# Sine blocks of 3, 4, 5 and 4 tiles on ScalarE in place of five blocks, with the first field's copy and first norm moved among the third block's envelopes

## The chip, the core and the metric

The kernel runs on one core of one Trainium2 chip. The metric is the device time of one execution in microseconds (us), the median of several runs. TensorE is written PE, VectorE DVE, ScalarE ACT, GpSimd POOL and SyncE, which issues the DMAs, SP. Each engine works through its own list of instructions in order, and waits at an instruction until the semaphores that it names have reached their values.

## What is computed

A small language-model tower over 4 sequences of 512 tokens, width 64. It has three parts: a token field, a two-way selective state-space layer with norms, and a routed feed-forward layer. The change is in the first:

```
for s in range(4):                                   # scales
    width = abs_w * multiscale_widths[s] + 1e-05
    z = xd / width[..., None]                        # xd: position minus the token's centre
    basis = exp(-0.5 * z * z) * cos(phase[..., None] + 2 * pi * z)
    basis_total += basis * (amp_scale[..., None] * scale_weights[s] ** 2)
semantic_field = einsum('bsp,bsd->bpd', basis_total, amps)
h = semantic_field
h = h + attn(layernorm(h))                           # two scans over the width of 64, forward and back
h = h + ffn(layernorm(h))                            # only the best half of the tokens
```

## The kernel before

**Tiles.** The tokens are cut into 16 tiles of 128 (`TILES`), four for each of the four sequences; a tile holds 128 tokens by 4 scales by 512 positions. For each tile j there is a fixed chain over four engines:

- DVE `prepare(j)`: the distances `xd` (L960), four phases in whole numbers `turn` (L974, one for each scale), from tile 3 on the square `xd2` (L980), and a shift of `turn` (L982).
- ACT `envelope(j)`: four exponentials `env<-xd2` (L1046), one for each scale.
- ACT `wave(j)`: one sine over all four scales, `turn<-turn` (L1054).
- DVE `multiply(j)`: `env<-env,turn` over all four scales (L965).
- PE field of tile j: four matrix products `bank<-env,amps` (L747), each shown as two MATMULs, so eight to a tile. The four tiles of a sequence add up in one bank; ACT `field_out(b)` copies it to `h1` (L1058).

**Rings.** `env` has 6 buffers, `turn` 6, `xd2` 5. So `envelope(j)` waits for the field product of tile j-6, `prepare(j)` for the multiply of tile j-6, and its square for the envelope of tile j-5:

```
if j >= RE:
    ac.wait_ge(s_field, j - RE + 1)
```

**Order.** Each engine's order is written out by hand. `TOKEN_ORDER` is ACT's and `DVE_ORDER` is DVE's. ACT needs another function table for sines than for exponentials, so the envelopes and the sines come in blocks, with an `ACT_TABLE_LOAD` at each change (L1204 for exponentials, L1053 for sines). PE takes the tiles in order; the amplitudes `amps` that the field product reads come from DVE's job `amplitudes`, which needs `ctx_exp` from ACT's job `context`.

**Early slots.** Between the tiles of sequences 2 to 4 the first steps of the state-space layer are run for sequences 0 and 1, numbered by slot: slot 0 is PE's centring of the first norm, slot 1 ACT's two evacuations of it (L1078, L1079), slot 3 ACT's logarithm and exponential for it (L1068, L1082), after which POOL multiplies (`xn`, L1253); slots 5 to 11 are projections on PE with ACT's Silu (L1092), Softplus (L1102), and two copies, and POOL's product `dtx` (L1258); slots 11 to 16 are the norm and projections of sequence 1. `SLOTS_PE` sets behind which tile PE runs each slot (slot 0 behind tile 4, slots 1 and 2 behind tile 5, 3 to 6 behind tile 6, 7 to 10 behind tile 7), and it is the same in both kernels.

**The scan stage.** After `multiply(15)` DVE begins 128 steps of a product (L941) and a scan (L955); ACT makes one decay (L1186) for each, POOL one read-out (L1294), PE the sums (L735). Its first product waits for `multiply(15)`.

Of the kernel before, what the change touches and what calls it, by code (L numbers as in the profile page):

```python
# [36 lines left out]
TILES = BATCH * ST  # L37
# [132 lines left out]
def run(kind, *tiles):  # L170

    return [(kind, t) for t in tiles]
# [6 lines left out]
    + run("square", 2) + run("envelope", 2) + run("amp_exponent", 0)  # L179
    + run("hidden1", 0, 1, 2, 3) + run("wave", 0, 1, 2) + run("hidden2", 0, 1, 2, 3)  # L180
    + run("exp_table", 1) + run("envelope", 3, 4) + run("logit_rows", 0) + run("envelope", 5) + run("context", 0)
    + run("wave", 3, 4, 5)
    + run("exp_table", 2) + run("envelope", 6, 7, 8) + run("wave", 6, 7, 8) + run("field_out", 0)
    + run("exp_table", 3) + run("envelope", 9) + run("slot", 1) + run("envelope", 10) + run("slot", 3) + run("envelope", 11)
    + run("wave", 9, 10, 11) + run("slot", 7, 10, 11) + run("field_out", 1)
    + run("envelope", 12, 13) + run("slot", 12) + run("envelope", 14) + run("slot", 14) + run("envelope", 15)
    + run("wave", 12, 13, 14, 15) + run("field_out", 2))

DVE_ORDER = (
    run("prepare", 0, 1) + run("constants", 0) + run("prepare", 2, 3, 4, 5) + run("multiply", 0, 1, 2)  # L190
    + run("prepare", 6) + run("amplitudes", 0)
    + [job for j in range(7, TILES) for job in (("multiply", j - 4), ("prepare", j))]
    + run("multiply", 12, 13, 14, 15))

SLOTS_PE = {4: range(0, 1), 5: range(1, 3), 6: range(3, 7), 7: range(7, 11), 8: range(11, 12), 9: range(12, 14),
# [43 lines left out]
def build(nc, ids, w64, w128, pos, const, out):  # L239
    with ExitStack() as ctx:  # L240
# [768 lines left out]
        def _(ac):  # L1009
# [39 lines left out]
            def wave(j):  # L1049

                ac.wait_ge(s_turn, j + 1)
                if j % 3 == 0 and j < TILES - 1:
                    nc.scalar.preload_act_table_set("silu_and_others")  # L1053
                act(turn[:, j % RT, :, :], turn[:, j % RT, :, :].bitcast(I32), ACT.Sin, scale=TWO_PI / 2.0 ** 32).then_inc(s_sin, 1)  # L1054

# [154 lines left out]
            def slot(s):  # L1210
                for name, v in early([s]):
                    small(name, v)

            ac.wait_ge(s_w64_in, 16)
            jobs = {"hidden1": hidden1, "hidden2": hidden2, "square": square, "exp_table": exp_table, "logit_rows": logit_copy,
                    "envelope": envelope, "wave": wave, "context": context, "amp_exponent": amp_exponent,
                    "field_out": field_out, "slot": slot}
            for kind, t in TOKEN_ORDER:
# [170 lines left out]
```

## Time and profile before

| | us |
|---|---|
| median of 3 runs | 395.53 (394.35 to 396.29) |
| the profiled execution | 395.71 |
| its span in the trace | 392.5 |

What lies around the span is the difference, 3.2 us. The profile gives, for each engine, when each instruction started, how long it took, and what ended the idle time before it. Times in the rows are counted from the start of the span. In a row of the timeline, `x4` means four instructions merged, with the time from the first's start to the last's end.

### The profile page before, as it was taken

To read this page: it belongs to the slowest core of one execution; us is meant where nothing else is said; L and a number is where in the kernel's file an instruction comes from. 1 tells how busy PE (TensorE), PEld (TensorE's weight loads), DVE (VectorE), ACT (ScalarE), POOL (GpSimd) and SP (SyncE) were. 2 spreads that over 40 slices of the span, in tenths; PEclk is the share of its full clock that TensorE was granted. 3 is DMA by queue.
4 is the path that set the end of the run, shared out by engine and by line. 5 is a ranking of instruction groups with operands and counts; after the bars stand their busy time and mean duration, and the time that the engine had idled before them with its cause. 6 is when DMAs were issued, how large, how long until landed. Compare 5 with 4: busy or idle time off the path is not lost. (4 is left out here: it accounts for less than half of the span.)

```text
span 392.5 us, 3833 instructions
## 1 busy us (share of the span) xinstructions
PE 312.3 (80%) x955; PEld 89.3 (23%) x956; DVE 360.6 (92%) x487; ACT 305.3 (78%) x406; POOL 213.6 (54%) x173
## 2 busy tenths in 40 slices
PE   0869649777998999989788689759697787888874
PEld 0423223222322322212212112112121121313221
DVE  2999999999995998999999999999999999799854
ACT  2399996799889758797896895997983979788550
POOL 6000000004411177778888778679689799789520
PEclk9998958968998999999999999887998899999999
DMA  8300000000008328556165274183183174100000
GB/s 282 115 2 0 0 1 0 0 2 0 1 0 171 83 67 183 127 113 169 46 143 139 49 157 125 42 177 104 42 193 96 35 146 141 36 13 0 13 14 14
DMA packets 16501, 29.81 MB, mean 76 GB/s; under 512 B 3232, under 2 KB 3232, under 8 KB 16224
## 3 DMA queue, kind: packets, MB, share of 16 engines
q1 hardware_dynamic: 16480, 29.58, 31.0%
q8 instruction: 7, 0.11, 0.1%
q14 instruction: 14, 0.11, 0.1%
HBM read 3.88 MB, written 0.52 MB: 11 GB/s over the span
## 5 line engine op out<-in xcount | busy, mean ns | idle before, releaser
L955 DVE TENSOR_TENSOR_SCAN turn<-bank,turn 128x512 f32<-128x512 f32 x128 | 154.5, 1209 | 4.9 <-ACT bank L1186 4.9
L1186 ACT ACTIVATE bank<-xd,neg_A 128x512 f32<-128x512 f32 x112 | 75.0, 684 | 27.5 <-DVE turn L955 27.1
L1294 POOL TENSOR_TENSOR env<-turn,env 128x512 f32<-128x512 f32 x63 | 79.4, 1273 | 12.0 <-DVE turn L955 7.6
L747 PE MATMUL bank<-env,amps 128*64 128x512 f32 x128 | 61.4, 633 | 5.6 <-DVE amps L870 5.6
L941 DVE TENSOR_TENSOR turn<-bank,amps 128x512 f32<-128x512 f32 x96 | 63.5, 663 | 0.4 <-PE bank L715 0.3
L1253 POOL TENSOR_TENSOR xn<-hot,first_split 64x512 f32<-64x512 f32 x4 | 10.2, 2562 | 91.2 <-ACT first_split L1082 91.2
L1294 POOL TENSOR_TENSOR turn<-turn,amps 128x512 f32<-128x512 f32 x32 | 40.6, 1271 | 34.5 <-DVE turn L955 30.9
L1046 ACT ACTIVATE env<-xd,neg_half 128x512 f32<-128x512 f32 x64 | 40.7, 712 | 7.3 <-DVE xd L980 3.7
L1294 POOL TENSOR_TENSOR turn<-turn,env 128x512 f32<-128x512 f32 x32 | 40.6, 1271 | 10.2 <-DVE turn L955 5.5
L965 DVE TENSOR_TENSOR env<-env,turn 128x2048 f32<-128x2048 f32 x16 | 36.1, 2284 | 4.8 <-ACT turn L1054 4.8
L609 PE MATMUL bank<-env,w_sb 128*128 128x512 f32 (+1 forms) x50 | 27.9, 667 | 14.7 <-ACT env L1092 7.7
L735 PE MATMUL bank<-turn,const_sb 128*32 128x512 f32 x128 | 34.1, 613 | 6.2 <-POOL turn L1294 6.2
L715 PE MATMUL bank<-hid,const_sb 128*128 128x512 f32 x64 | 36.4, 650 | 0.6 <-DVE turn L941 0.6
L735 PE MATMUL bank<-env,const_sb 128*32 128x512 f32 x128 | 30.5, 648 | 3.6 <-POOL env L1294 2.9
L974 DVE TENSOR_SCALAR turn<-xd,turn_w,phase 128x512 int32<-128x512 f32 x64 | 30.6, 543 | 0.6
L609 PE MATMUL bank<-xn,w_sb 128*128 128x512 f32 x40 | 23.1, 687 | 8.0 <-POOL xn L1253 5.1
L1054 ACT ACTIVATE turn<-turn 128x2048 f32<-128x2048 int32 x16 | 29.4, 1900 | 0.1
L747 PEld LDWEIGHTS bank<-env,amps 128*64 128x64 f32 x128 | 18.2, 146 | 48.8 <-issue 42.9
L941 DVE TENSOR_TENSOR turn<-bank,first_rest 128x512 f32<-128x512 f32 x32 | 21.2, 664 | 0.0
L982 DVE TENSOR_SCALAR turn<-turn 128x2048 int32<-128x2048 int32 x16 | 19.5, 1220 | 0.1
L715 PEld LDWEIGHTS bank<-hid,const_sb 128*128 128x128 f32 x64 | 9.7, 191 | 29.2 <-issue 13.4
L609 PEld LDWEIGHTS bank<-env,w_sb 128*128 128x128 f32 (+1 forms) x50 | 8.4, 189 | 32.4 <-ACT env L1092 14.5
(189 smaller groups left out, 452.1 us busy)
## 6 DMA issues: line engine op xcount, KB each, us to landing
env<-hid SPq DMA_DIRECT2D x96, 64.0 KB, 2.0
xd<-turn SPq DMA_DIRECT2D x24, 256.0 KB, 4.7
amps<-turn SPq DMA_DIRECT2D x24, 256.0 KB, 4.7
amps<-hid SPq DMA_DIRECT2D x32, 64.0 KB, 2.7
first_rest<-turn SPq DMA_DIRECT2D x8, 256.0 KB, 4.7
ids_sb<-ids SPq DMA_DIRECT2D x1, 1024.0 KB, 7.8
pos_sb<-pos SPq DMA_DIRECT2D x1, 1024.0 KB, 12.3
xd<-first_rest SPq DMA_DIRECT2D x4, 256.0 KB, 4.8
```

The costliest lines, as they stand in the source:

```text
L609: last = mm(shared[k % 2][0:rows, 0:rhs.shape[-1]], lhsT, rhs, start=i == 0, stop=i == len(pairs) - 1)
L715: mm(b_rep[k % 2][:, :], sel[:, m, :], Bt[:, v % 2, :], start=True, stop=True).then_inc(s_brep, 1)
L735: mm(y_ps[32 * g:32 * g + 32, :], ssum, hc[c % RH], start=False, stop=m == M - 1, tile_position=(0, 32 * g)).then_inc(s_ysum, 1)
L747: last = mm(field_ps[b % 2][0:D, :], amps[:, j, s, :], env[:, j % RE, s, :], start=t == 0 and s == 0, stop=t == ST - 1 and s == SCALES - 1)
L941: v_.tensor_tensor(drive[c % RC], b_rep[(M * v + m) % 2][:, :], dx_rep[k % RQ], ALU.mult).then_inc(s_drive, 1)
L955: v_.tensor_tensor_scan(state[c % RS], decay[c % RD][:, :], drive[c % RC], 0.0, ALU.mult, ALU.add).then_inc(s_state, 1)
L965: v_.tensor_tensor(env[:, j % RE, :, :], env[:, j % RE, :, :], turn[:, j % RT, :, :], ALU.mult).then_inc(s_wave, 1)
L974: last = v_.tensor_scalar(fixed[:, s, :], xd[:, j % RD2, :], turn_w[:, j, s:s + 1], phase[:, j:j + 1], ALU.mult, ALU.add)
L1046: last = act(env[:, j % RE, s, :], xd2[:, j % RX, :], ACT.Exp, scale=neg_half[:, j, s:s + 1])
L1054: act(turn[:, j % RT, :, :], turn[:, j % RT, :, :].bitcast(I32), ACT.Sin, scale=TWO_PI / 2.0 ** 32).then_inc(s_sin, 1)
L1186: act(decay[c % RD][:, :], dt_rep[k % RP], ACT.Exp, scale=neg_A[:, v // BATCH, p:p + 1]).then_inc(s_decay, 1)
L1294: tt(hc[c % RH], state[c % RS], c_rep[k % RW], ALU.mult).then_inc(s_hc, 1)
```

## The change

Three lists are edited; no instruction of the computation is added or taken away except one pair of table loads.

```diff
-    + run("wave", 3, 4, 5)
-    + run("exp_table", 2) + run("envelope", 6, 7, 8) + run("wave", 6, 7, 8) + run("field_out", 0)
-    + run("exp_table", 3) + run("envelope", 9) + run("slot", 1) + run("envelope", 10) + run("slot", 3) + run("envelope", 11)
-    + run("wave", 9, 10, 11) + run("slot", 7, 10, 11) + run("field_out", 1)
+    + run("envelope", 6) + run("wave", 3, 4, 5, 6)
+    + run("exp_table", 2) + run("envelope", 7, 8) + run("field_out", 0) + run("envelope", 9) + run("slot", 1)
+    + run("envelope", 10) + run("slot", 3) + run("envelope", 11)
+    + run("wave", 7, 8, 9, 10, 11) + run("slot", 7, 10, 11) + run("field_out", 1)
...
+WAVES = (0, 3, 7, 12)
...
-    + [job for j in range(7, TILES) for job in (("multiply", j - 4), ("prepare", j))]
+    + [job for j in range(7, 11) for job in (("multiply", j - 4), ("prepare", j))]
+    + [job for j in range(11, TILES) for job in (("prepare", j), ("multiply", j - 4))]
...
-                if j % 3 == 0 and j < TILES - 1:
+                if j in WAVES:
                     nc.scalar.preload_act_table_set("silu_and_others")
```

The new file has three lines more ahead of the functions, so each line number below is three higher in it.

ACT, from the end of `context` (its last instruction is the copy of `neg_A`) to the first sines of the block that ends with tile 11. Before:

```order
L1197 ACTIVATE neg_A<-neg_A 128x32
L1053 ACT_TABLE_LOAD
L1054 ACTIVATE turn<-turn 128x2048 x3
L1204 ACT_TABLE_LOAD
L1046 ACTIVATE env<-xd2,neg_half 128x512 x12
L1053 ACT_TABLE_LOAD
L1054 ACTIVATE turn<-turn 128x2048 x3
L1058 ACTIVATE h1<-bank4 64x512
L1204 ACT_TABLE_LOAD
L1046 ACTIVATE env<-xd2,neg_half 128x512 x4
L1078 ACTIVATE hot<-bank6 64x512
```

The same place now:

```order
L1200 ACTIVATE neg_A<-neg_A 128x32
L1049 ACTIVATE env<-xd2,neg_half 128x512 x4
L1056 ACT_TABLE_LOAD
L1057 ACTIVATE turn<-turn 128x2048 x4
L1207 ACT_TABLE_LOAD
L1049 ACTIVATE env<-xd2,neg_half 128x512 x8
L1061 ACTIVATE h1<-bank4 64x512
L1049 ACTIVATE env<-xd2,neg_half 128x512 x4
L1081 ACTIVATE hot<-bank6 64x512
```

The four exponentials of tile 6 moved ahead of the sines of tiles 3 to 5, the sine of tile 6 joined these, and the copy `h1` of the first field moved from behind the sines of tiles 6 to 8 to between the envelopes of tiles 8 and 9. The sines of tiles 7 and 8 are now in the block of tiles 9 to 11.

DVE, from `multiply(6)` on. Before:

```order
L965 TENSOR_TENSOR env<-env,turn 128x2048
L960 TENSOR_SCALAR xd<-pos_sb,center 128x512
L974 TENSOR_SCALAR turn<-xd,turn_w,phase 128x512 x4
L980 TENSOR_TENSOR xd2<-xd 128x512
L982 TENSOR_SCALAR turn<-turn 128x2048
L965 TENSOR_TENSOR env<-env,turn 128x2048
```

The same place now:

```order
L968 TENSOR_TENSOR env<-env,turn 128x2048
L963 TENSOR_SCALAR xd<-pos_sb,center 128x512
L977 TENSOR_SCALAR turn<-xd,turn_w,phase 128x512 x4
L983 TENSOR_TENSOR xd2<-xd 128x512
L985 TENSOR_SCALAR turn<-turn 128x2048
L963 TENSOR_SCALAR xd<-pos_sb,center 128x512
L977 TENSOR_SCALAR turn<-xd,turn_w,phase 128x512 x4
L983 TENSOR_TENSOR xd2<-xd 128x512
L985 TENSOR_SCALAR turn<-turn 128x2048
L968 TENSOR_TENSOR env<-env,turn 128x2048
```

Behind `prepare(10)` now comes `prepare(11)` and only then `multiply(7)`; from there to the end each preparation stands ahead of a multiply that stood ahead of it. At the end of the list four multiplies (of tiles 12 to 15) followed the last preparation, and now five do (tiles 11 to 15).

## Rows read from the trace of the kernel before

**Rows 1.** Busy time by stage (PE, PEld, DVE, ACT, POOL), granted clock, DMA

```profile
59.00:132.00 73.00, 63.08 (x128) 18.86 (x127) 67.89 (x77) 64.42 (x77) 12.17 (x3) 0.89 0.15 33
132.00:368.00 236.00, 198.78 (x607) 50.55 (x607) 229.00 (x271) 187.64 (x262) 191.45 (x156) 0.96 0.42 98
```

**Rows 2.** DVE's waits over the span: total us, times, longest us

```profile
DVE turn L955 <- ACT bank L1186: 4.9, 5, 2.1
DVE env L965 <- ACT turn L1054: 4.8, 1, 4.8
```

**Rows 3.** ACT in order of time, from context on: start, us, instruction, idle before

```profile
51.92 0.23 ACT L1197 ACTIVATE neg_A<-neg_A 128x32 f32<-128x32 f32 x1
52.18 1.28 ACT L1053 ACT_TABLE_LOAD   x1
53.47 5.51 ACT L1054 ACTIVATE turn<-turn 128x2048 f32<-128x2048 int32 x3
...
62.74 2.56 ACT L1046 ACTIVATE env<-xd,neg_half 128x512 f32<-128x512 f32 x4 [2.46 <-PE bank L747]
66.17 2.56 ACT L1046 ACTIVATE env<-xd,neg_half 128x512 f32<-128x512 f32 x4 [0.87 <-PE bank L747]
```

**Rows 4.** PE in order of time, the first field products

```profile
56.50 19.87 PE L747 MATMUL bank<-env,amps 128*64 128x512 f32 x40 [5.56 <-DVE amps L870]
81.24 1.97 PE L609 MATMUL bank<-h,const_sb 128*64 128x512 f32 x2 [4.87 <-ACT h L1058]
```

**Rows 5.** Busy time by engine and granted clock (0.50 here), the same columns as rows 1

```profile
56.00:60.00 4.00, 3.50 (x5) 1.01 (x6) 4.00 (x5) 3.98 (x3) 0.00 (x0) 0.50 0.00 0
```

**Rows 6.** DVE in order of time, amplitudes to multiply of tile 4

```profile
55.22 4.63 DVE L870 TENSOR_TENSOR amps<-loc,ctx_w 128x1024 f32<-128x1024 f32 x4
59.77 2.28 DVE L965 TENSOR_TENSOR env<-env,turn 128x2048 f32<-128x2048 f32 x1
61.97 0.48 DVE L960 TENSOR_SCALAR xd<-pos_sb,center 128x512 f32<-128x512 f32 x1
...
64.32 0.68 DVE L980 TENSOR_TENSOR xd<-xd 128x512 f32<-128x512 f32 x1
64.92 1.22 DVE L982 TENSOR_SCALAR turn<-turn 128x2048 int32<-128x2048 int32 x1
66.06 2.28 DVE L965 TENSOR_TENSOR env<-env,turn 128x2048 f32<-128x2048 f32 x1
```

**Rows 7.** ACT in order of time, last envelope and sines

```profile
117.35 2.56 ACT L1046 ACTIVATE env<-xd,neg_half 128x512 f32<-128x512 f32 x4 [1.09 <-DVE xd L980]
...
121.22 7.31 ACT L1054 ACTIVATE turn<-turn 128x2048 f32<-128x2048 int32 x4
```

**Rows 8.** DVE in order of time, last square to first product of the scans

```profile
116.63 0.69 DVE L980 TENSOR_TENSOR xd<-xd 128x512 f32<-128x512 f32 x1
117.23 1.22 DVE L982 TENSOR_SCALAR turn<-turn 128x2048 int32<-128x2048 int32 x1
123.24 8.90 DVE L965 TENSOR_TENSOR env<-env,turn 128x2048 f32<-128x2048 f32 x4 [4.78 <-ACT turn L1054]
132.17 1.89 DVE L941 TENSOR_TENSOR turn<-bank,amps 128x512 f32<-128x512 f32 x3
```

**Rows 9.** ACT in order of time, slot 3, and from Silu to Softplus

```profile
88.72 0.68 ACT L1068 ACTIVATE first_split<-bank,const_sb 64x512 f32<-64x512 f32 x1 [0.24 <-PE bank L609]
89.43 0.63 ACT L1082 ACTIVATE first_split<-first_split 64x512 f32<-64x512 f32 x1
...
99.47 1.25 ACT L1092 ACTIVATE loc<-bank,w_sb 128x512 f32<-128x512 f32 x2
...
102.97 0.69 ACT L1102 ACTIVATE first_rest<-bank,dt_b 128x512 f32<-128x512 f32 x1 [0.95 <-PE bank L609]
```

**Rows 10.** POOL in order of time, its second product of this stage

```profile
103.73 4.47 POOL L1258 TENSOR_TENSOR first_rest<-first_rest,loc 128x512 f32<-128x512 f32 x1 [9.12 <-ACT first_rest L1102]
```

**Rows 11.** DVE in order of time, a distance beside that product

```profile
106.98 1.50 DVE L960 TENSOR_SCALAR xd<-pos_sb,center 128x512 f32<-128x512 f32 x1
```

## The prediction

> **What bounds the kernel now.** I read the busy times by stage first. In the token stage (59 to 132 us) DVE is busy 67.89 of 73 us and ACT 64.42; in the scan stage DVE is busy 229.00 of 236 us [rows 1]. So DVE sets the end in both, and what delays its first product of the scans, at 132.17 us [rows 8], delays the end. The list of DVE's waits says how little it idles: 4.9 us in five pieces in the scans, and one wait of 4.8 us for a sine [rows 2]. That one stands at the end of the token stage: the last preparation ends at 118.45 (117.23 + 1.22) and the multiply of tile 12 begins at 123.24 [rows 8], because the envelope of tile 15, a table load and the sine of tile 12 stand between the last square (ready at 117.32) and it [rows 7]. So the chain "envelope, load, first sine, multiply" takes 123.24 - 117.35 = 5.89 us; from the square being ready it is 5.92, and DVE has only the shift, 1.13 us, to do meanwhile. I keep this chain as a unit, as it comes back below.
>
> Two more units, from DVE's timeline [rows 6]: a multiply takes its place for 61.97 - 59.77 = 2.20 us, a preparation for 66.06 - 61.97 = 4.09, together 6.29; inside a preparation the square is ready 65.00 - 61.97 = 3.03 after the start and the shift starts 2.95 after it.
>
> **What the change adds: a wait on ACT.** After context ACT is free at 52.15 (51.92 + 0.23) and begins a table load and three sines that end at 58.98 [rows 3]. In the changed list the envelope of tile 6 stands there instead. It reuses the buffer of tile 0 and so needs the field product of tile 0. In the trace of before this very instruction starts at 62.74, released by PE [rows 3]: it waited 2.46 us although the load, the sines and another load stood ahead of it. What it waits for cannot come earlier. PE begins the product at 56.50, released by the amplitudes [rows 4], which DVE writes in 4.63 us for four sequences from 55.22 [rows 6], the first at about 56.38 (a quarter of it); they need context, which is not moved. PE then needs 62.74 - 56.50 = 6.24 us, at a granted clock of 0.50 [rows 5], the 1.2 GHz level; the next tile takes 66.17 - 62.74 = 3.43 [rows 3]. Nothing ahead of this in PE's or DVE's list is changed. So ACT stands idle from 52.15 to 62.74, 10.59 us, and what is queued behind it are the sines of tiles 3 to 6. Those are awaited at once: DVE reaches the multiply of tile 3 at 59.77 [rows 6]. With the unit of 5.89 it now starts at 62.74 + 5.89 = 68.63. **First wait of DVE: 8.86 us.**
>
> **The second wait.** From there DVE does four pairs (multiplies 3 to 6, preparations 7 to 10), 4 x 6.29, and reaches preparation 11, which now stands ahead of multiply 7, at 93.79. Its square is ready at 96.82, the preparation ends at 97.88. Multiply 7 needs the sine of tile 7, which the change put behind the envelope of tile 11, in the longer block: envelope, load, sine again, 96.82 + 5.92 = 102.74. ACT is not later than that by its own work: the envelope of tile 10 waits for a square at 92.73 (68.63 + 3 x 6.29 + 2.20 + 3.03) and ends at 95.32, and slot 3 behind it takes 90.06 - 88.72 = 1.34 [rows 9], which leaves 0.2 us before the square of tile 11. **Second wait: 102.74 - 97.88 = 4.86 us.** Before, DVE did multiply 7 without a wait, since its sine had been done in the earlier block.
>
> **The third wait, in the place of the old one.** Four pairs begin at 102.74 (multiplies 7 to 10, preparations 12 to 15). Preparation 15 starts at 102.74 + 3 x 6.29 + 2.20 = 123.81, its square is ready at 126.84, the sine of tile 12 lets DVE go at 126.84 + 5.92 = 132.76. Until then DVE has multiply 11, moved behind the last preparation, which ends its place at 130.10. **Third wait: 2.66 us**, where it was 4.78: this part of the change works as far as it goes, as 2.20 us of work now cover the chain. ACT is ready for the last envelope in time: before, it was ready at 117.35 - 1.09 = 116.26 [rows 7], 13.29 us after Softplus began [rows 9]; now five sines begin at 102.74 - 2.02 = 100.72 (the sine leads the multiply by 123.24 - 121.22), last 7.31 + 1.80 (1.80 is four sines less three, 7.31 - 5.51), and Softplus follows 3.50 after the Silus begin [rows 9], so at 109.73 + 3.50 = 113.23 and ready at 126.52.
>
> The multiply of tile 12 so moves from 123.24 to 132.76, by 9.52 us. Check by the waits: 8.86 + 4.86 + 2.66 - 4.78 = 11.60, less the two distances of before that took 1.50 in place of 0.48 beside a POOL product [rows 11] (two of them, of like length), 2.04, is 9.56.
>
> **POOL beside DVE.** Those two stretched distances are in the old time but not in my units. In the new order the first POOL product follows slot 3 at about 96.7 and meets only the shift of tile 11, ahead of a wait: nothing. The second follows Softplus by 103.73 - 102.97 = 0.76 [rows 9, 10], so at 113.99; the shift of preparation 13 begins at 102.74 + 6.29 + 2.20 + 2.95 = 114.18. That is the same meeting as before, and I charge 1.02. The third falls near the last square: nothing to 1.02. So the terms are 0 to 2.04, and I take 1.02, the one whose meeting I can place: 9.52 + 1.02 = 10.54.
>
> **What is removed.** One load for sines and one for exponentials, 1.28 us each [rows 3], lie on ACT in stretches where it now waits for DVE or PE anyway, so they gain nothing. PE's wait of 4.87 us for the copy of the first field [rows 4] goes or shrinks; nothing on DVE waited for it, so nothing too. The price if that cover were absent is the second rival's.
>
> **The scan stage.** It begins when multiply 15 ends, and all that leads up to it (the last envelope, sines, Silus, POOL's product, the spreads by DMA that wait for the last preparation and envelope) shifts with it by about the same 10 us. DVE had 7 us idle in 236 there, so it can't take the delay back. The sum: 395.71 + 10.54 = 406.2. The profiled execution lies 0.18 above the median of the runs, far inside what a measurement here can tell, about 0.5% or 2 us.
>
> **The rivals.**
>
> *Only the first wait costs.* If the sines of tiles 7 and 12 came without a wait, DVE would lose 8.86, win back 4.78, and, should POOL's meetings go too, 2.04: 397.8 to 399.8. For it: the old wait is real and multiply 11 now covers some of it. Against: the second and third waits follow from one chain of 5.92 us against 1.06 and 3.26 us of DVE work. Chance 0.04.
>
> *Faster, by the table loads.* ACT has 2 x 1.28 = 2.56 us less to do; if its own work made the wait of 4.78 us, that would shrink to 2.2 and the time to 393.1. It decides where the envelope of tile 6 finds its buffer free at 52.15, that is if the field product of tile 0 were done 10.59 us sooner than the rows have it; its amplitudes alone come at 56.38. Also the last envelope of before waited 1.09 us for DVE [rows 7], so ACT's work was not what made that wait. Chance 0.02. In the trace a load takes 1.28 us and the sine starts 0.01 us behind it [rows 3]. The Trainium skill has a rule for this side, in "ScalarE: Activation LUTs", section "Rules for kernel authors": finish everything that uses one set before changing to another, and count about 2.7 us for each change. By that figure the two loads saved would be worth an estimated 5.4 us and the time would be 390.3; the rows bear out 1.3 of the 2.7 us.
>
> *The wait on ACT moves nothing.* The kernel would stay at 395.7 if multiply 3 did not need a sine queued behind the wait. It does, and there is no other DVE work ahead of it. Chance 0.02.
>
> *TensorE's clock makes it worse.* PE idles longer between the field products now, and one tile at the lower level took 6.24 in place of 3.43, 2.81 more. The statistics of slots 3 and 14 come from PE and stand ahead of the envelopes of tiles 11 and 15 with 0.2 and 0.3 us to spare on ACT. If such a slow stretch falls on one of them, up to 2.81 is added: 406.2 to 409.0, say 408. Chance 0.12.
>
> **Numbers.** The three waits as worked out: 0.80, at 406.2, and between 405.2 (no meeting with POOL) and 407.3 (two). With 1 us of measurement below, and most of the clock's case above, the range is 404.2 to 408.4; it leaves out the first three rivals, 0.08, and the far end of the fourth. Slower by over 0.5%: 0.80 + 0.12 + 0.04 = 0.96; same 0.02, faster 0.02.
>
> **What would show it.** In the changed trace: ACT idle about 10.6 us ahead of an envelope, released by PE at 62.7; DVE idle for about 8.9, 4.9 and 2.7 us, each ahead of a multiply and released by a sine; the first product of the scans at about 142.7 in place of 132.17; the scan stage as long as before. The prediction is wrong if the first field product is done much before 62.7, if DVE has only one long wait, or if the scan stage gets shorter.

## The result: 2.3% slower, 405.22 us against 395.91

The changed kernel's median is 405.22 us (403.28 to 407.69, 4 runs) against 395.91 us of the kernel before (394.35 to 398.24, 4 runs), a ratio of 1.0233 with a 95% interval of 1.0155 to 1.0312: it is slower, and whether by more than 2% these runs leave open. The profiled execution took 403.28 us, the lowest of the four; its span is 401.5.

DVE's list of waits in the changed kernel, total us, times and longest, answers to [rows 2]:

```profile
DVE env L968 <- ACT turn L1057: 15.1, 3, 7.7
...
DVE turn L958 <- ACT bank L1189: 3.5, 4, 2.1
```

One wait of DVE for a sine has become three, 15.1 us in place of 4.8; the waits inside the scans fell from 4.9 to 3.5. DVE in order of time shows the three (start, us, instruction, idle before), and answers to [rows 6, 8, 11]:

```profile
53.78 4.63 DVE L873 TENSOR_TENSOR amps<-loc,ctx_w 128x1024 f32<-128x1024 f32 x4
66.15 2.29 DVE L968 TENSOR_TENSOR env<-env,turn 128x2048 f32<-128x2048 f32 x1 [7.74 <-ACT turn L1057]
...
100.25 2.29 DVE L968 TENSOR_TENSOR env<-env,turn 128x2048 f32<-128x2048 f32 x1 [4.78 <-ACT turn L1057]
...
109.25 2.87 DVE L977 TENSOR_SCALAR turn<-xd,turn_w,phase 128x512 int32<-128x512 f32 x4
...
132.16 8.89 DVE L968 TENSOR_TENSOR env<-env,turn 128x2048 f32<-128x2048 f32 x4 [2.58 <-ACT turn L1057]
141.09 1.89 DVE L944 TENSOR_TENSOR turn<-bank,amps 128x512 f32<-128x512 f32 x3
```

ACT in order of time shows what stands behind each, and answers to [rows 3, 7]:

```profile
50.47 0.23 ACT L1200 ACTIVATE neg_A<-neg_A 128x32 f32<-128x32 f32 x1
60.27 2.56 ACT L1049 ACTIVATE env<-xd,neg_half 128x512 f32<-128x512 f32 x4 [9.58 <-PE bank L750]
62.85 1.28 ACT L1056 ACT_TABLE_LOAD   x1
64.14 7.31 ACT L1057 ACTIVATE turn<-turn 128x2048 f32<-128x2048 int32 x4
...
94.36 2.56 ACT L1049 ACTIVATE env<-xd,neg_half 128x512 f32<-128x512 f32 x4 [0.29 <-DVE xd L983]
96.94 1.28 ACT L1056 ACT_TABLE_LOAD   x1
98.23 9.11 ACT L1057 ACTIVATE turn<-turn 128x2048 f32<-128x2048 int32 x5
...
126.28 2.56 ACT L1049 ACTIVATE env<-xd,neg_half 128x512 f32<-128x512 f32 x4 [3.19 <-DVE xd L983]
```

ACT idles 9.58 us ahead of the envelope of tile 6, and the sines of tiles 3 to 6 come behind it. At 94.36 and 126.28 the last envelope of a block starts as its square is ready, and the sine follows by the same chain as before: 100.25 - 94.36 = 5.89 and 132.16 - 126.28 = 5.88 us. The field product of tile 0, for which ACT waits, is PE's first here (the row merges nine MATMULs), and the row below it gives 4 us of busy times and the granted clock beside it, as in [rows 4, 5]:

```profile
55.06 5.52 PE L750 MATMUL bank<-env,amps 128*64 128x512 f32 x9 [5.67 <-DVE amps L873]
```

```profile
56.00:60.00 4.00, 4.00 (x9) 1.21 (x8) 2.41 (x3) 0.00 (x0) 0.00 (x0) 0.75 0.00 0
```

To compare executions I cut each in four: until the amplitudes start on DVE, from there to the first product of the scans, the scans, and the rest. The last two, before and after, from the windows (the columns of [rows 1]):

```profile
132.17:367.98 235.81, 198.59 (x607) 50.54 (x607) 228.87 (x270) 187.45 (x261) 191.43 (x156) 0.96 0.42 98
367.98:392.50 24.52, 15.02 (x50) 4.61 (x48) 13.03 (x31) 8.97 (x13) 3.42 (x3) 1.00 0.06 13
```

```profile
141.09:375.43 234.34, 195.94 (x602) 49.73 (x602) 228.86 (x270) 187.38 (x261) 191.25 (x156) 0.96 0.42 99
375.43:401.50 26.07, 16.59 (x50) 5.23 (x48) 13.02 (x32) 8.97 (x13) 3.41 (x3) 0.89 0.06 13
```

So the span's 9.0 us are: the amplitudes 1.44 sooner (53.78 against 55.22; ahead of everything that is edited, DVE waits 1.5 us in place of 3.1 for the transfer of the token ids), amplitudes to scans 87.31 against 76.95, +10.36; scans -1.47; the rest +1.55, at a granted clock of 0.89 in place of 1.00 for PE. These are one execution of each kernel, whose whole times differ by 7.57 us (403.28 - 395.71); the medians differ by 9.31.

### The profile page after: what moved, and what is told of

Same layout as the page of the kernel before. It is cut to its first block and busy times, and to the rows that moved or that the text cites. A ratio compares the mean times of both kernels' runs of the same rounds, so it can differ in the third digit from the quotient of the medians.

```text
span 401.5 us, 3830 instructions
## 1 busy us (share of the span) xinstructions
PE 311.9 (78%) x955; PEld 88.7 (22%) x956; DVE 360.6 (90%) x487; ACT 302.5 (75%) x404; POOL 206.3 (51%) x173
## 5 line engine op out<-in xcount | busy, mean ns | idle before, releaser
L750 PE MATMUL bank<-env,amps 128*64 128x512 f32 x128 | 63.8, 650 | 17.6 <-DVE env L968 11.9
L1256 POOL TENSOR_TENSOR xn<-hot,first_split 64x512 f32<-64x512 f32 x4 | 6.3, 1564 | 98.3 <-ACT first_split L1085 98.2
L968 DVE TENSOR_TENSOR env<-env,turn 128x2048 f32<-128x2048 f32 x16 | 36.1, 2283 | 15.1 <-ACT turn L1057 15.1
L977 DVE TENSOR_SCALAR turn<-xd,turn_w,phase 128x512 int32<-128x512 f32 x64 | 32.5, 572 | 0.6
L612 PE MATMUL bank<-xn,w_sb 128*128 128x512 f32 x40 | 20.6, 621 | 5.8 <-POOL xn L1256 2.9
```

The costliest lines, as they stand in the source:

```text
L612: last = mm(shared[k % 2][0:rows, 0:rhs.shape[-1]], lhsT, rhs, start=i == 0, stop=i == len(pairs) - 1)
L750: last = mm(field_ps[b % 2][0:D, :], amps[:, j, s, :], env[:, j % RE, s, :], start=t == 0 and s == 0, stop=t == ST - 1 and s == SCALES - 1)
L968: v_.tensor_tensor(env[:, j % RE, :, :], env[:, j % RE, :, :], turn[:, j % RT, :, :], ALU.mult).then_inc(s_wave, 1)
L977: last = v_.tensor_scalar(fixed[:, s, :], xd[:, j % RD2, :], turn_w[:, j, s:s + 1], phase[:, j:j + 1], ALU.mult, ALU.add)
```

## The experiments

Each was timed in five rounds beside the kernel before, on one chip with those of its group. "To scans" is the time from the start of the amplitudes to the first product of the scans, "scans" from there to the end of the last scan, both in the profiled execution.

| kernel | median us | ratio to before, 95% interval | to scans | scans |
|---|---|---|---|---|
| before (its first profile) | 395.5 to 397.0 | | 76.95 | 235.81 |
| changed | 405.22 | 1.0233, 1.0155 to 1.0312 | 87.31 | 234.34 |
| x1 own buffer | 397.72 | 1.0020, 0.9986 to 1.0053 | 79.49 | 235.60 |
| x2 cover | 408.24 | 1.0292, 1.0240 to 1.0344 | 84.14 | 240.42 |
| x3 DVE order only | 396.62 | 1.0006, 0.9973 to 1.0040 | 74.77 | 239.54 |
| x4 prepare first | 397.60 | 0.9997, 0.9957 to 1.0037 | 74.76 | 236.96 |
| x5 field copy only | 397.14 | 1.0012, 0.9983 to 1.0041 | 77.90 | 235.29 |
| x6 pair back | 405.56 | 1.0218, 1.0180 to 1.0256 | 87.36 | 233.74 |
| x7 slots later | 396.35 | 1.0006, 0.9976 to 1.0036 | 76.94 | 235.30 |
| x8 slots and prepare | 394.98 | 0.9963, 0.9930 to 0.9996 | 74.73 | 235.02 |
| x9 copy later only | 397.12 | 1.0018, 0.9988 to 1.0047 | 76.94 | 237.05 |
| x10 all three | 393.96 | 0.9957, 0.9920 to 0.9994 | 74.73 | 234.76 |
| x11 second cover only | 403.49 | 1.0169, 1.0132 to 1.0205 | 85.32 | 234.67 |

My theory was the prediction's: three waits of DVE for a sine. The rivals were the moved field copy, the table loads, PE's clock, and DVE's own order.

**x1: the first wait's cause taken away.** The token ids' storage has the size of an envelope buffer and is free by then.

```diff
+        env_six = ids_sb[:, :, :].bitcast(F32)
+        def env_of(j):
+            return env_six if j == 6 else env[:, j % RE, :, :]
...
-                if j >= RE:
+                if j >= RE and j != 6:
                     ac.wait_ge(s_field, j - RE + 1)
```

> The changed kernel, with one more envelope buffer for tile 6 alone (the token ids' storage, not read any more by then), so that this envelope does not wait for the first field product; nothing else differs and nothing is left out. Theory of the three waits: DVE's first wait (7.7 us in the changed kernel's profile) goes, the second (4.8) and the third (2.6) stay, and the time falls by 7 to 9 us against the changed kernel, to about 397.5, still 1 to 3 us above the kernel before. Rival, that the moved field copy and norm or PE's clock make the loss: the time stays above 402. Rival, that the saved pair of table loads is worth its 2.6 us once nothing waits in front: 393.

DVE in x1, in order of time, at the multiplies that end the three waits:

```profile
59.32 2.28 DVE L974 TENSOR_TENSOR env<-env,turn 128x2048 f32<-128x2048 f32 x1
...
93.42 2.29 DVE L974 TENSOR_TENSOR env<-env,turn 128x2048 f32<-128x2048 f32 x1 [4.78 <-ACT turn L1063]
...
125.33 8.90 DVE L974 TENSOR_TENSOR env<-env,turn 128x2048 f32<-128x2048 f32 x4 [2.58 <-ACT turn L1063]
```

The multiply of tile 3 starts at once, the other two waits are what they were. 397.72 is 7.5 us below the changed kernel, and the way to the scans is 79.49 - 76.95 = 2.54 longer than before, as 4.78 + 2.58 - 4.78 = 2.58 asks. The first wait is most of the loss: without it the time can't be told from that of the kernel before, and the 2.54 us of the other two show in the trace alone. The saved pair of loads doesn't show even here.

**x2 and x11: more DVE work behind the last square of a block.** x2 puts `prepare(10), prepare(11)` ahead of `multiply(6)` and `prepare(14), prepare(15)` ahead of `multiply(10)`; x11, run later, only the former, and this is its edit:

```diff
-    + [job for j in range(7, 11) for job in (("multiply", j - 4), ("prepare", j))]
-    + [job for j in range(11, TILES) for job in (("prepare", j), ("multiply", j - 4))]
+    + [job for j in range(7, 10) for job in (("multiply", j - 4), ("prepare", j))]
+    + run("prepare", 10, 11) + run("multiply", 6, 7)
+    + [job for j in range(12, TILES) for job in (("prepare", j), ("multiply", j - 4))]
```

> The changed kernel with another order on DVE alone: preparation 11 ahead of multiply 6, and preparations 14 and 15 next to each other ahead of multiply 10; nothing is left out. Theory, that the second and third wait are the chain from the last square of a block to its first sine, 5.9 us, less the DVE work that stands between: one multiply more (2.2 us) cuts the second wait from 4.8 to about 2.6, two more work pieces bring the third towards 0.5 unless ACT itself is then late (2.0), the first wait stays at 7.7, and the time falls by 2 to 4 us, to 401 to 403. Rival, that these waits come from ACT's own work and not from the square: nothing changes, 405.

DVE in x2, in order of time: both waits shrink as expected, and then the scans wait for PE.

```profile
101.17 2.29 DVE L969 TENSOR_TENSOR env<-env,turn 128x2048 f32<-128x2048 f32 x1 [2.58 <-ACT turn L1058]
...
130.36 9.15 DVE L969 TENSOR_TENSOR env<-env,turn 128x2048 f32<-128x2048 f32 x4 [0.73 <-ACT turn L1058]
...
147.45 0.69 DVE L945 TENSOR_TENSOR turn<-bank,amps 128x512 f32<-128x512 f32 x1 [2.42 <-PE bank L719]
```

The way to the scans is 3.2 us shorter than in the changed kernel (84.14 against 87.31, with a first wait that was 1.5 us longer in this execution, 9.22), but the scans take 6.1 us more. The time missed: 408.24 where 401 to 403 was expected. What I had left out is PE: with `multiply(10)` one preparation later than in the changed kernel, PE waits 5.45 us for it, its field product of tile 10 is later, and behind it come the projections of sequence 1 and the field products of tiles 11 to 15, in PE's order. x11 leaves `multiply(10)` alone:

> The changed kernel with preparation 11 ahead of multiply 6 on DVE, and everything from preparation 12 on in the changed kernel's order; nothing is left out. It is the half of the earlier cover run that leaves multiply 10 in its place. Theory: the second wait falls from 4.8 to 2.6 us, the third stays at about 2.6, the last field products are not held up by a late multiply 10, so the scans stay near 234.5 us and the time falls by about 2 us to 403.3. Rival, that any cover is given back at the start of the scans, as in the earlier run: 405 to 408.

DVE in x11, at the multiply that ends the second wait:

```profile
99.18 2.29 DVE L969 TENSOR_TENSOR env<-env,turn 128x2048 f32<-128x2048 f32 x1 [2.58 <-ACT turn L1058]
```

It is 2.58 in place of 4.78, exactly one multiply's 2.20 less; the third wait is still 2.58, the scans take 234.67, and the way to them is 1.99 us shorter than in the changed kernel. The median, 403.49, is where it was expected; that it lies 1.7 below the changed kernel's the runs alone don't show, as the two intervals overlap. The size of such a wait is the chain less the DVE work that covers it.

**x3 and x4: DVE's order alone, on ACT's order of before.** x3 takes the change's `DVE_ORDER`, x4 puts each preparation ahead from tile 7 on:

```diff
-    + [job for j in range(7, TILES) for job in (("multiply", j - 4), ("prepare", j))]
+    + [job for j in range(7, TILES) for job in (("prepare", j), ("multiply", j - 4))]
```

> The kernel before with the change's DVE order alone (from tile 11 on each preparation ahead of its multiply); ACT's order and its blocks are those of before, nothing is left out. Theory: the last square is ready 2.2 us sooner, but ACT was only 1.1 us early for the last envelope, so DVE's last wait falls from 4.8 by about 2.2 while multiply 11 takes 2.2 of it, and the scans begin 0 to 1.1 us sooner: 394.5 to 395.9, no change that can be told. Rival, that the DVE order is what costs: 398 or more.

> The kernel before with each preparation from tile 7 to 15 ahead of the multiply of four tiles earlier on DVE; ACT's order is that of before, nothing is left out. Theory: the square of tile 8, for which ACT waited 2.6 us, comes 2.2 us sooner, all of ACT's later work up to 2 us sooner, and one multiply covers 2.2 us of the last chain: the scans begin 2 to 2.7 us sooner, 393 to 394. Rival, that ACT's waits are not on the path: 395.9.

DVE's order costs nothing in time (0.9973 to 1.0040): that rival falls. Both kernels reach the scans 2.2 us sooner; in x3 I had expected at most 1.1, but ACT had another 0.95 us to give, its wait ahead of Softplus [rows 9], which is gone there. Not all of it is kept: the scans take 3.7 and 1.2 us more than before. In x3 DVE's waits in the first twelve steps are 4.10 us in place of 2.04, which takes the gain; 2.05 us more is a wait near the end of the scans that has another source (see x9). In x4 they are 2.58, and its profiled execution keeps 1.0 us. Its time missed: 397.60 where 393 to 394 was expected. The other half of the change, ACT's order with DVE's order of before, was not tried: `multiply(7)` would wait for a sine that is queued behind the envelope of tile 11, and that for a square that is queued behind `multiply(7)`.

**x5: the field copy alone,** ahead of the sines of tiles 6 to 8 on ACT's order of before.

```diff
-    ... run("envelope", 6, 7, 8) + run("wave", 6, 7, 8) + run("field_out", 0)
+    ... run("envelope", 6, 7, 8) + run("field_out", 0) + run("wave", 6, 7, 8)
```

> The kernel before with one edit on ACT: the copy of the first field goes ahead of the sines of tiles 6 to 8 instead of behind them; nothing is left out. It is the part of the change that frees PE from its wait of 4.9 us for that copy. Theory: no engine that sets the end waited for PE there, so the first product of the scans stays within 0.7 us of where it is (77 us after the amplitudes), and the time within 1 us of 395.8. Rival, that PE's wait was on the path: 391 to 393.

PE in x5, in order of time, where it waits next:

```profile
85.95 1.97 PE L609 MATMUL bank<-hot,const_sb 128*64 128x512 f32 x2 [5.16 <-ACT hot L1079]
```

PE's wait of 4.87 us for the copy [rows 4] is gone, and PE waits 5.16 at the next thing that it needs of ACT, the evacuation of slot 1. The time is unchanged; the rival falls. The way to the scans is 0.95 us longer, where I had allowed 0.7: POOL's third product met DVE's phases of the last preparation, which took 2.86 us in place of 1.92.

**x6: the pair of table loads put back,** where ACT waited for DVE ahead of the envelope of tile 9.

```diff
-    ... run("field_out", 0) + run("envelope", 9) + run("slot", 1)
+    ... run("field_out", 0) + run("sine_table", 0) + run("exp_table", 3) + run("envelope", 9) + run("slot", 1)
```

> The changed kernel with the saved pair of table loads put back on ACT, ahead of the envelope of tile 9, where ACT waits 3.2 us for DVE; nothing is left out. Theory: the pair is hidden, the three waits of DVE stay (first 7.5 to 9.5 us by PE's clock, second 4.8, third 2.6) and the time stays at 405 within 1.5 us. Rival, that each load has its price wherever it stands: 407.8, or 410 by the skill's 2.7 us for a change of set.

ACT in x6, in order of time:

```profile
82.22 1.28 ACT L1218 ACT_TABLE_LOAD   x1
83.51 1.28 ACT L1207 ACT_TABLE_LOAD   x1
85.45 2.56 ACT L1049 ACTIVATE env<-xd,neg_half 128x512 f32<-128x512 f32 x4 [0.66 <-DVE xd L983]
```

The pair fills a wait, 0.66 us of it are left where the changed kernel has 3.25, and the time is 405.56. The two loads that the change saves were worth nothing in it.

**x7 to x10: what sets the start of the scans.** A second theory, from x2 to x4: the last field product on PE comes too late for a sooner DVE. ACT copies it (`field_out(3)`, behind step 3 of the scans), and behind that copy are queued the loads and the Softplus of the next sequence and the ninth decay. x7 moves PE's projections of sequence 1 behind tile 11, x8 adds x4's order, x9 moves the copy alone behind step 5, x10 is all three.

```diff
-            10: range(14, EARLY)}
+            11: range(14, EARLY)}
...
-                    if c == 3:
+                    if c == 5:
                         field_out(BATCH - 1)
```

> The kernel before with PE's projections of sequence 1 (slots 15 and 16) behind tile 11 in place of tile 10; nothing else differs, nothing is left out. Theory of a second chain at the start of the scans: the field products of tiles 11 to 15 queue on PE behind those projections, which wait for POOL; ACT's copy of the last field, ahead of the sixth decay, waits for the last of them, and the scans for it. With the field product of tile 11 ahead, the last field product ends 3 to 5 us sooner, the two waits of 1.2 and 0.5 us at the start of the scans go, and the scans take about 234.3 us in place of 235.8: 394.3. Rival, that the scans' length is only scatter: 395.8.

> Both at once on the kernel before: each preparation from tile 7 on ahead of the multiply of four tiles earlier, and PE's projections of sequence 1 behind tile 11; nothing is left out. Theory of two chains: the scans begin 2.2 us sooner (74.8 us after the amplitudes in place of 77), and with the last field product sooner too nothing of it is given back: the scans take at most 235 us, and the time is 392 to 393.5. Rival, that DVE's sooner start is always given back: 395.8.

> The kernel before with one edit on ACT in the scan stage: the copy of the last field stands behind step 5 of the scans in place of step 3; nothing is left out. Theory: ACT waited some 3 us at that copy for PE's last field product, with the decays of steps 6 and 7 queued behind it, and DVE's waits of 1.2 and 0.5 us at the start of the scans come from there; with two decays ahead of the copy these two waits go and the scans take about 234.2 us in place of 235.3 to 235.8. Rival, that these waits come from the table loads of the next Softplus: 235.5, nothing changes. Either way the time is within 2 us of 396.

> Preparations ahead of multiplies from tile 7, PE's projections of sequence 1 behind tile 11, and the copy of the last field behind step 5 of the scans, all on the kernel before's order of ACT; nothing is left out. Theory: first product 74.7 us after the amplitudes, scans 233.5 to 234.5 us, in all 3 to 3.5 us less than before: 392.5 to 393.5. Rival: as without the copy's move, 395.

x7 missed: the copy came 10.36 us behind the first product of the scans in place of 10.84, not 3 to 5 sooner, as PE now waited 2.35 us for `multiply(12)` and ran the next two field products in 8.75 us where x8 has 7.08. x9 missed too: with the decays of steps 6 and 7 ahead of the copy, the scans still wait 0.94 and 0.48 us for the later one, and took 237.05. So the copy's own place isn't it. The scans of x9 were longer elsewhere: at 321.19 DVE waits 2.01 us for a product of PE (L609) that it doesn't wait for in the kernel before, and the granted clock in the 10 us up to there is 0.83, where it is 1.00 at the same place of the kernel before. x1 and x3 have the same wait (2.14 and 2.05 us), also at 0.83; in the other ten, x10 with the same edit among them, it is 0.50 or nothing, at 1.00. So it goes with the clock of the execution and not with the edit. What holds over the kernels is the lag itself, from the first product of the scans to that copy, against DVE's waits in the first twelve steps:

| | changed, x1, x6, x11 | x8 | x5, x7 | before | x4 | x3 | x2 |
|---|---|---|---|---|---|---|---|
| lag of the copy, us | 8.66 | 10.08 | 10.4 | 10.84 | 11.39 | 13.03 | 14.91 |
| DVE's waits, us | 0.20 | 1.37 | 1.66 | 2.04 | 2.58 | 4.10 | 5.91 |

x9 and x10, whose copy stands two steps later, have 10.88 with 1.78 us and 10.53 with 1.09. The table alone is an association over one execution of each. The experiment is x8 against x4, which differ only in PE's projections: the lag is 1.31 us less, these waits 1.21 and the scans 1.94.

x8 and x10 are faster than the kernel before, 0.9963 and 0.9957 with intervals below 1 (some 0.4%, and less than I expected: 394.98 where I had 392 to 393.5, and 393.96 where I had 392.5 to 393.5), and so than the changed one: ACT's order of before, DVE's preparations first, and PE's projections later. x8's DVE in order of time:

```profile
119.41 8.90 DVE L965 TENSOR_TENSOR env<-env,turn 128x2048 f32<-128x2048 f32 x4 [2.58 <-ACT turn L1054]
128.34 1.89 DVE L941 TENSOR_TENSOR turn<-bank,amps 128x512 f32<-128x512 f32 x3
```

The last wait is 2.58 in place of 4.78 [rows 8], and the scans' 235.02 give nothing back. That x10 is better than x8 isn't shown: their intervals overlap.

## Why the prediction was right, and where it was not

*The first wait.* 7.74 us where I had 8.86; counted from start to start, as the prediction counts, it is 7.82, as the profile leaves out 0.08 in which two instructions overlap. The mechanism is shown by x1. The size was off by the field product of tile 0: ACT was released 5.21 us after PE began it (60.27 - 55.06), not 6.24, as the granted clock rose sooner (0.75 in the stretch where it had been 0.50 [rows 5]). I took one execution's 6.24 for a constant; over the kernels here it lay between 5.2 and 6.7. By the sign that I had set, a first field product done much before 62.7, the prediction was wrong here: it was done at 60.27, of which 1.44 us is the sooner start and 1.03 the clock.

*The second and third wait.* 4.78 and 2.58 us against 4.86 and 2.66, the same but for that 0.08; x1 and x6 repeat both to 0.01, and x11 shows what they are made of.

*POOL beside DVE.* Mis-sized: I charged 1.02 for one meeting. There were two, and they fell on the phases (L977): the four took 2.87 in place of 1.92 at 109.25 and again at 122.78, together 1.90. The third product, which I had put between nothing and 1.02, met the last preparation. POOL in order of time:

```profile
110.57 1.27 POOL L1261 TENSOR_TENSOR first_rest<-first_rest,loc 128x512 f32<-128x512 f32 x1 [13.98 <-ACT first_rest L1105]
```

It began at 110.57, inside the phases, and these were 0.95 longer. Softplus did not wait for PE this time, so the product came sooner than I had placed it. The two errors, -1.04 and +0.88, nearly cancel, and the way to the scans grew by 10.36 where I had 10.54.

*The scan stage* is the step that failed. I wrote that DVE's 7 us of idle "can't take the delay back"; 1.47 us of it was taken back, and a shorter scan stage was one of my own signs of being wrong. DVE's waits in the scans fell from 6.8 to 5.3 us. The first twelve steps of before waited 2.04 us (0.33 for PE and 1.71 of the 4.9 for ACT in [rows 2]), with the last field copied 10.84 us behind the first product; in the changed kernel the lag is 8.66, and 0.20 us of these waits are left. PE in order of time at the projections of sequence 1, before and then changed, shows where its queue stood:

```profile
119.63 3.64 PE L609 MATMUL bank<-xn,w_sb 128*128 128x512 f32 x4 [2.50 <-POOL xn L1253]
```

```profile
125.97 1.99 PE L612 MATMUL bank<-xn,w_sb 128*128 128x512 f32 x4
129.64 3.65 PE L750 MATMUL bank<-env,amps 128*64 128x512 f32 x8 [1.68 <-DVE env L968]
```

Before, PE waited for POOL's third product and began the projections 12.54 us ahead of the scans; now it begins them 15.12 us ahead, without that wait, and then waits for DVE. POOL's product began 2.09 us sooner against the scans and took 1.28 us in place of 3.24. x1, without the first wait, and x11, with a second wait of 2.58, have the same 15.12, 8.66 and 0.20, so neither of these two waits makes it; no run takes POOL's product alone. I had looked at PE's queue for what it releases in the token stage, and not for when it would be empty.

*The clock.* The rival that it would make the statistics late did not come: the envelopes of tiles 11 and 15 waited for DVE (0.29 and 3.19), not PE. Instead it took 1.55 us in the last stretch, where the changed kernel's profile has 0.89 and that of before 1.00. Over the kernels with ACT's order of before this stretch is either 24.4 to 24.5 us at 1.00 (before, x5, x7, x8) or 25.8 to 27.1 at 0.85 to 0.93 (x3, x4, x9, x10), so it needs no change of ACT's order; but the five kernels with the changed order all have it long, and with one execution of each it isn't shown that the change has no part in it.

*The table loads.* Hidden, as forecast (x6): the longer blocks saved ACT's own time, of which it had some to spare.

*The time.* 405.22 us lies 0.98 below the 406.2 forecast. The three waits carry it; that it came so close is luck, as the errors of the terms, -1.04, +0.88, -1.47 and +1.55 us in the profiled execution, cancel.

## What to carry to other kernels

Before an instruction is moved ahead in an engine's list, look for the latest thing that it waits for and for what is then queued behind it: one envelope moved past three sines made an engine that is not the bound stop the one that is. At each change of function the wait is the chain from the last input of the block to the first output of the next, 5.9 us here, less the work that the waiting engine still has, and each piece of work put between takes its length off (2.20 us in x11), as long as the engine waited for is not itself late (1.85 of 2.20 in x2) and a third engine is not held up. A block of B tiles in a ring of 6 leaves at most 6 - B multiplies for that, so longer blocks save table loads and lose cover.

## What the runs showed of the hardware

- **A product right behind a wait varies.** The field product of tile 0 takes 5.2 to 6.7 us from its start to ACT's release in the twelve kernels in which ACT waits for it: 5.21 (changed), 5.25 (x6), 5.31 (x4), 6.24 (before), 6.69 (x2). PE idled 5.6 to 6.4 us ahead of it in all of them; it starts at the lower of the two levels (0.50) and the clock rises inside it, at a different place each time (it stands at 1.00 from 58.3 us on in the changed kernel, from 62.1 in that of before and from 63.1 in x2), which makes 1.5 us between kernels with the same work up to there. The Trainium skill, "TensorE: Matmul & The Clock Gate", section "Part 1: The HAM clock gate (the "warmup" mystery)", reports a differing count of products at the lower clock from run to run of one kernel; the traces, one of each kernel, agree in that the time at the lower level differs.
- **POOL's products** of 64 and 128 rows took 1.27 to 1.28 us at 110.57 and 123.16 of the changed kernel, 4.47 in the kernel before [rows 10], and 5.46 in x8, each time beside a preparation of DVE. POOL and DVE in order of time in x8:

```profile
112.50 5.46 POOL L1253 TENSOR_TENSOR xn<-hot,first_split 64x512 f32<-64x512 f32 x1 [8.12 <-ACT first_split L1082]
```

```profile
110.98 1.91 DVE L974 TENSOR_SCALAR turn<-xd,turn_w,phase 128x512 int32<-128x512 f32 x4
...
114.55 2.28 DVE L965 TENSOR_TENSOR env<-env,turn 128x2048 f32<-128x2048 f32 x1
```

  Who pays changes with where POOL begins. With further phases still to come DVE paid 0.95 and POOL nothing. With only the shift of 1.22 us beside it (94.16 of the changed kernel) POOL took 2.43, 1.16 more. Begun in the last phase (x8, 112.50 inside 110.98 + 1.91) or just behind the start of the shift (before, 103.73), POOL ended only 1.1 to 1.2 us behind the end of the multiply that follows (114.55 + 2.28 = 116.83 and 112.50 + 5.46 = 117.96 in x8), as if it had done most of its 1.27 us only then. The Trainium skill, "SBUF — State Buffer", section "Who interferes with whom", says of VectorE in its two-port modes that whoever issues first, VectorE or GpSimd, has the port pair that they share for the whole instruction, while the other is blocked. DVE's 0.95 and POOL's 1.16 us fit that, though no row here shows the mode. POOL's 5.46 us exceed its own 1.27 by 4.19, more than any one instruction of DVE beside it (2.28), so one blocked instruction does not account for them.
